# One attention and feed-forward kernel: queue and first turn reordered, and another order of constants, biases and roundings behind the last head

### Which function is being tuned?

```
xn = layernorm(x)
q = rms_norm(xn @ q_w + q_b) * nq_s                  # 16 heads of 128
k_img = rms_norm(ctx @ ki_w + ki_b) * nki_s;  v_img = ctx @ vi_w + vi_b
out = softmax(q k^T / sqrt(128)) v                   # the text part of the context is empty
x = x + out @ o_w + o_b
h = bf16(layernorm(bf16(layernorm(x))) * ln_w + ln_b)
h = bf16(quant(h) @ quant(W1)^T + b1)                # quant: 8 bits, one exponent for 32 values
h = bf16(gelu(h))
h = bf16(quant(h) @ quant(W2)^T + b2)
x = x + bf16(bf16(layernorm(x)) + h)
```

### What was edited?

Six things are done. In the order of the queue, the load of W1 moves from the first quarter of the first turn into the second, behind the transposes of the inputs and probabilities there, and so do the spread factors of that quarter; the store of the block late_z moves behind the transposes of the last pair of heads. In the first turn, the key factors of the first block of the second tile are taken one slot later, and the weights are rounded and turned in other slots. Behind the last head, two of the four group constants of d = 1 to 4 lie in a PSUM bank. The fp32 product of the identity with a bias row becomes two fp16 products of a matrix of 1/128 with the high and low parts of the bias. The rounding of d = 4 moves to VectorE, and roundings, late_b's end and small results come in another order. The last block's three small steps are all VectorE's.

```
@@ -719,7 +719,7 @@
             return context_of(k, b.first, u)
 
         W_STEPS, W_PIECES, W_COLS = 4, 8, 512
-        W_SLOTS, W_TURN_SLOTS = tuple(range(5, 13)), (10, 11, 14, 15)
+        W_SLOTS, W_TURN_SLOTS = (5, 6, 7, 8, 9, 11, 13, 15), (10, 11, 17, 18)
 
         def weight_raw(i):
 
@@ -764,7 +764,7 @@
 
         LAST = n_blocks - BLOCKS - 1
         GROUPS = ((0, 1), (1, 3), (3, 5))
-        ON_DVE = 2
+        ON_DVE = (2, 4)
         late_z, late_a, late_b = Item(LAST - 3), Item(LAST - 2), Item(LAST - 1)
         late_turn, last_pair, last_head = Item(n_tiles - 2), Item(n_pairs - 1), Item(n_heads - 1)
 
 
+        rows_bank = k["bank"][3]
+
         def d_gconst_of(i, d):
             per = FF // GROUP
-            return gy[:, 256 + i * per:256 + (i + 1) * per] if d == 0 else gram_row[:, (4 * i + d - 1) * per:(4 * i + d) * per]
+            if d == 0:
+                return gy[:, 256 + i * per:256 + (i + 1) * per]
+            if i < 2:
+                return rows_bank[:, (6 + 2 * (d - 1) + i) * per:(7 + 2 * (d - 1) + i) * per]
+            return gram_row[:, (4 * i + d - 1) * per:(4 * i + d) * per]
 
         def d_up_of(d):
+
+        q_parts, q_spare = q_h[:].rearrange("p a b t -> p (a b t)"), q_l[:].rearrange("p a b t -> p (a b t)")
+        b1_h, b1_l = q_parts[:, 0:FF], q_parts[:, FF:2 * FF]
+        b2_h, b2_l = q_spare[:, 0:DIM], q_spare[:, DIM:2 * DIM]
+        mean_of_rows = k_h[:, 0:P]
 
         def d_top_of(d):
             per = FF // GROUP
@@ -916,9 +928,15 @@
 
                 def body(turn):
                     for u in range(BLOCKS):
-                        spread_factors(*block_of(turn, u, 3))
+                        if turn.first > 0 or u > 1:
+                            spread_factors(*block_of(turn, u, 3))
                         turn_inputs(*block_of(turn, u, 4))
                         turn_probs(at_tile(turn, 8, 2 * u - 1))
+                        if turn.first == 0 and u == 1:
+                            sp.wait_ge(wo_lo, 4)
+                            sp.dma_start(late[0].rearrange("p (a n) -> p a n", n=DIM),
+                                         k["W1"].rearrange("(a p) n -> p a n", p=P)).then_inc(w_loaded[1], 16)
+                            spread_factors(*block_of(turn, u, 3))
                         turn_mid(block_of(turn, u, -7)[0])
                         if turn.first == 0 and u == 2:
                             sp.wait_ge(w_done, W_PIECES // 2)
@@ -930,23 +948,23 @@
                             sp.dma_start(late[1].rearrange("p (a n) -> p a n", n=FF),
                                          k["W2"].rearrange("(a p) n -> p a n", p=P)).then_inc(w_loaded[0], 16)
                             turn_probs(Item(0))
-                            sp.wait_ge(wo_lo, 4)
-                            sp.dma_start(late[0].rearrange("p (a n) -> p a n", n=DIM),
-                                         k["W1"].rearrange("(a p) n -> p a n", p=P)).then_inc(w_loaded[1], 16)
                         if u > 0 or turn.first > 0:
                             turn_probs(at_tile(turn, 8, 2 * u))
                         b, _, v = block_of(turn, u, -7)
-                        if b.exists(n_blocks):
+                        if b.exists(n_blocks) and b.first != late_z.first:
                             need(sp, y_done, b, n_blocks)
                             sp.dma_start(out_rows[bass.ds(b.value * P, P), :], y_out[:, v % 2, :]).then_inc(stored[v % 2], 16)
 
                 turns(sp, body)
                 turn_probs(last_pair)
-                for b in (late_a, late_b):
+                for b in (late_z, late_a, late_b):
                     need(sp, y_done, b, n_blocks)
                     sp.dma_start(out_rows[b.value * P:(b.value + 1) * P, :], y_out[:, b.value % 2, :]).then_inc(stored[b.value % 2], 16)
                 for d in range(BLOCKS + 1):
-                    sp.wait_ge(d_y, d + 1)
+                    if d < BLOCKS:
+                        sp.wait_ge(d_y, d + 1)
+                    else:
+                        sp.wait_ge(d_res, d + 2)
                     sp.dma_start(out_rows[(LAST + d) * P:(LAST + d + 1) * P, :], d_ring(d)).then_inc(d_stored, 16)
                 for u in range(2):
...
@@ -1176,8 +1194,11 @@
                             gram_block(ahead, u)
                         if s == 1:
                             ff_up(fresh + -1, 1)
+                        if late_slot(turn, j) == 4:
+                            key_factors(Item(BLOCKS))
                         if s == 3:
-                            key_factors(ahead)
+                            if late_slot(turn, j) != 3:
+                                key_factors(ahead)
                             ff_down(fresh + -2, fresh + -1)
                         if turn.first == n_tiles - 1 and j == 11:
                             d_turn_in(0)
@@ -1220,6 +1241,11 @@
                     if q == 1 and heads[-1] == QUAD - 1:
                         mm.then_inc(d_omm, 1)
 
+                def row_bias(dst, high, low):
+                    pe.wait_ge(d_rows, 5)
+                    for i, part in enumerate((high, low)):
+                        pe.matmul(dst, mean_of_rows, part, start=i == 0, stop=False)
+
                 def d_up_bias(d, half):
                     if d == 1:
                         pe.wait_ge(av_lo, n_heads)
@@ -1228,7 +1254,7 @@
                     if d >= 3:
                         pe.wait_ge(d_upo, 2 * (d - 2) + half + 1)
                     cols = slice(half * 512, (half + 1) * 512)
-                    pe.matmul(d_up_bank(d, half)[:], ident[:], b1_row[:, cols], start=True, stop=False)
+                    row_bias(d_up_bank(d, half)[:], b1_h[:, cols], b1_l[:, cols])
 
                 def d_up_half(d, half):
                     pe.wait_ge(d_hT, group_of(d) + 1)
@@ -1261,13 +1287,17 @@
                     mm.then_inc(d_tmid, 1)
 
                 def d_down(d):
-                    pe.wait_ge(d_gT, d + 1)
+                    if d == 0:
+                        pe.wait_ge(d_gT, 1)
                     if d == 1:
+                        need(pe, up_done, late_b, n_blocks, 2)
+                    if d == 2:
                         need(pe, out_step, late_b, n_blocks, OUT_STEPS, 1)
-                    if d >= 2:
+                    if d >= 3:
                         pe.wait_ge(d_dn, d)
                     dst = d_down_bank(d)[:, 0:DIM]
-                    pe.matmul(dst, ident[:], b2_row[:], start=True, stop=False)
+                    row_bias(dst, b2_h, b2_l)
+                    pe.wait_ge(d_gT, d + 1)
                     for c in range(FC):
                         mm = pe.matmul(dst, d_act_of(d)[:, c * P:(c + 1) * P], w2T[:, c, :], start=False, stop=c == FC - 1)
                     mm.then_inc(d_fl2, 1)
@@ -1284,7 +1314,7 @@
                     if half == 1:
                         need(pe, up_done, late_b, n_blocks, 2, 1)
                     cols = slice(half * 512, (half + 1) * 512)
-                    pe.matmul(bank_ff[:], ident[:], b1_row[:, cols], start=True, stop=False)
+                    row_bias(bank_ff[:], b1_h[:, cols], b1_l[:, cols])
                     for c in range(KC):
                         mm = pe.matmul(bank_ff[:], h_T[:, c * P:(c + 1) * P], w1T[:, c, cols], start=False, stop=c == KC - 1)
                     mm.then_inc(fl1_mm, 1)
@@ -1294,14 +1324,14 @@
                     if b.first == LAST - 2:
                         pe.wait_ge(scored, n_pairs)
                     else:
-                        need(pe, up_done, late_b, n_blocks, 2)
+                        pe.wait_ge(d_dn, 2)
                     for c in range(FC):
                         mm = pe.transpose(bank_m[:].bitcast(BF16)[:, c * P:(c + 1) * P], src[:, c * P:(c + 1) * P], ident_b[:])
                     mm.then_inc(ft2_mm, 1)
 
                 def late_down(b, bank_m):
                     pe.wait_ge(gT_done, late_count(b))
-                    pe.matmul(bank_m[:, 0:DIM], ident[:], b2_row[:], start=True, stop=False)
+                    row_bias(bank_m[:, 0:DIM], b2_h, b2_l)
                     for c in range(FC):
                         mm = pe.matmul(bank_m[:, 0:DIM], g_T[:, c * P:(c + 1) * P], w2T[:, c, :], start=False, stop=c == FC - 1)
                     mm.then_inc(fl2_mm, 1)
@@ -1335,15 +1365,17 @@
                 d_up_both(1)
                 d_up_both(2)
                 d_turn_mid(0)
+                d_biases(3)
+                d_turn_in(2)
                 d_down(0)
-                d_turn_in(2)
-                d_biases(3)
                 d_up_both(3)
+                d_biases(4)
+                d_up_both(4)
+                d_turn_mid(1)
+                d_down(1)
                 late_turn_mid(late_b, b_quant, bank_ff)
                 late_down(late_b, bank_ff)
-                d_biases(4)
-                d_up_both(4)
-                for d in range(1, BLOCKS + 1):
+                for d in range(2, BLOCKS + 1):
```

(86 more changed lines are left out.)

90 lines of the change are left out of this document (54 added, 36 removed).

### What does the profiler show before the change?

The page is one execution under the profiler, slowest core; times in us unless marked ns, Lnnn a source line. Parts: engine busy times, 40 slices in busy tenths (PEclk is TensorE's granted clock), DMA queues, the critical chain, the costliest instruction groups (busy, mean ns, idle before and its releaser), DMA issues.

```text
span 1061.2 us, 25159 instructions
## 1 busy us (share of the span) xinstructions
PE 1004.2 (95%) x9625; PEld 675.3 (64%) x9679; DVE 886.2 (84%) x2066; ACT 562.1 (53%) x852; POOL 671.8 (63%) x786
## 2 busy tenths in 40 slices
PE   7878999999999999999999999999999999999575
PEld 6644666666666666666666666666666666656443
DVE  5886887778889888898888898888988888887594
ACT  3533455446555555555565555556555655556144
POOL 3143763467777777777777767777777756565455
PEclk9998999999999999999999999999999999999879
DMA  9333333332334433433434334334333333322201
GB/s 357 126 90 88 63 63 63 62 60 48 68 73 73 72 75 62 78 74 62 78 68 69 70 74 73 69 68 78 69 69 73 57 55 56 56 51 42 40 0 35
DMA packets 221942, 77.19 MB, mean 73 GB/s; under 512 B 202928, under 2 KB 218880, under 8 KB 221312
## 3 DMA queue, kind: packets, MB, share of 16 engines
q1 hardware_dynamic: 221664, 75.54, 34.5%
q10 hardware_dynamic: 160, 0.04, 0.0%
HBM read 22.06 MB, written 4.19 MB: 25 GB/s over the span
## 4 chain that ended last, share of the span: by engine, by line
PE 80%; DVE 7%; POOL 3%; issue 2%; DMA 1%; ACT 1%; SPq 0%; POOLq 0%; DVEq 0%
PE bank L963 29%; PE bank L1014 14%; PE bank L1049 14%; PE bank L1000 8%; PE bank L1032 7%; PE bank L1073 3%; PE bank L1145 2%; PE bank L1135 2%; PE bank L1116 0%; DVE k_l L1982 0%; PE bank L1217 0%; DVE gram_row L2114 0%; DMA odd_h<-gy 0%; DVE q_l L1954 0%; DVE gy L2057 0%
## 5 line engine op out<-in xcount | busy, mean ns | idle before, releaser
L1361 ACT ACTIVATE q_h<-bank,vecs 128x512 f16<-128x512 f32 x128 | 87.9, 687 | 205.5 <-PE bank L963 205.5
L2001 DVE SCALAR_TENSOR_TENSOR a_l<-bank,vecs,a_h 128x512 f16<-128x512 f32 x124 | 92.9, 749 | 72.0 <-ACT a_h L1395 72.0
L1049 PE MATMUL bank<-wo_h,a_h 128*128 128x256 f16 x480 | 130.8, 273 | 1.3 <-issue 1.1
L1049 PE MATMUL bank<-wo_h,a_l 128*128 128x256 f16 x480 | 130.8, 273 | 0.0
L1049 PE MATMUL bank<-wo_l,a_h 128*128 128x256 f16 x480 | 130.8, 273 | 0.0
L1597 POOL TENSOR_TENSOR scores<-scores,row_max 128x512 f32<-128x512 f32 x63 | 65.7, 1042 | 95.6 <-DVE row_max L1976 95.6
L1608 POOL TENSOR_TENSOR scores<-scores,row_inv 128x512 f32<-128x512 f32 x63 | 65.7, 1042 | 73.2 <-DVE row_inv L2007 73.1
L1032 PE MATMUL bank<-p_T,v_h 128*128 128x128 f16 x1024 | 100.4, 220 | 12.0 <-issue 12.0
L1383 ACT ACTIVATE k_h<-bank,vecs 128x512 f16<-128x512 f32 x128 | 87.5, 684 | 38.3 <-PE bank L963 38.2
L1982 DVE SCALAR_TENSOR_TENSOR k_l<-bank,vecs,k_h 128x512 f16<-128x512 f32 x128 | 95.3, 745 | 14.4 <-ACT k_h L1383 14.4
L1032 PEld LDWEIGHTS bank<-p_T,v_h 128*128 128x128 f16 x1024 | 83.2, 99 | 34.8 <-issue 13.5
(11 more groups left out here) (380 smaller groups left out, 3177.7 us busy)
## 6 DMA issues: line engine op xcount, KB each, us to landing
x_ring<-in_x_dram SPq DMA_DIRECT2D x32, 128.0 KB, 2.4
inputs<-in_ctx_dram SPq DMA_DIRECT2D x30, 128.0 KB, 2.1
out_dram<-y_out SPq DMA_DIRECT2D x27, 128.0 KB, 1.7
raw_k<-in_L_xattn_ki_w_dram SPq DMA_DIRECT2D x4, 512.0 KB, 6.5
raw_q<-in_L_xattn_q_w_dram SPq DMA_DIRECT2D x4, 512.0 KB, 10.8
raw_v<-in_L_xattn_vi_w_dram SPq DMA_DIRECT2D x1, 2048.0 KB, 18.2
factors<-f_block SPq DMA_DIRECT2D x112, 16.0 KB, 1.8
x_ring<-in_L_xattn_nq_s_dram SPq DMA_DIRECT2D x1, 1024.0 KB, 10.5
```

The source lines that it names most:

```text
L1049: mm = pe.matmul(bank_o[:, 0:DIM], a[:, quad % 2, h, s * P:(s + 1) * P], w[:, head * DIM:(head + 1) * DIM], start=h == 0 and i == 0, stop= ...
L1361: act.activation(q_h[:, j % 2, :, half], product_bank(j, "q")[:].rearrange("p (b t) -> p b t", t=SEQ), ACT.Identity, bias=vecs[:, j:j + 1] ...
L2001: dve.scalar_tensor_tensor(a_l[:, (u - 1) % 2, s, :], product_bank(j, "a")[:], value_bias(j), a_h[:, (u - 1) % 2, s, :], ALU.add, ALU.subt ...
```

### How long did it take before?

| | before |
|---|---|
| median of three runs, us | 1058.81 |
| lowest and highest, us | 1058.54, 1059.77 |
| profiled execution: time, us | 1063.08 |
| profiled execution: span, us | 1061.2 |
| mean granted TensorE clock | 0.981 |
| TensorE busy | 1004.2 us (95%) |
| VectorE busy | 886.2 us (84%) |
| GpSimd busy | 671.8 us (63%) |
| ScalarE busy | 562.1 us (53%) |

### What did the forecast say?

TensorE was taken to bound the middle, left alone; the change acts at both ends, where TensorE waits. Gains of 6.5 us (last head), 4.5 (first turn) and 3.5 (behind it) sum to 14.5: 1044.3 us, within 1037.5 to 1052.

### Faster or slower?

The edit saved 0.74% of the run time.

| | before | after |
|---|---|---|
| median of five runs, us | 1058.81 | 1051.09 |
| lowest and highest, us | 1057.29, 1061.92 | 1049.84, 1053.61 |
| ratio, 95% interval | | 0.9926 [0.9905, 0.9948] |
| profiled execution: time, us | 1063.08 | 1051.6 |
| profiled execution: span, us | 1061.2 | 1049.8 |

The kernel is 7.7 us faster by the medians. The two profiled executions lie 11.4 us apart, as that of before was a long one. Stretches behind the last head are: in the traces of the same code they repeat to about 0.1 us, with one exception that is named where it occurs.

A forecast was written before the change was run, and what follows sets the result against it.

The forecast's parts named there:

- The side: Whole kernel: it becomes faster, chance 0.94, against 0.02 for the same and 0.04 for slower.
- The last head: Last pair's transposes, queued behind the store of late_z: they start 7.4 us earlier, counted as 6.5 us gained.
- the split of the biases: VectorE before the last values: estimated 2.5 us, using up most of its idle time there and a little more.
- The first turn: TensorE's waits for key factors and turned inputs, 3.9 us each: 1 us and 3.5 us gained, together 4.5 us.
- the first wait: First turn, TensorE's 3.9 us for key factors: mostly replaced by VectorE's own full queue, counted as 1 us gained.
- Behind the last head: VectorE's chain loses the 4.42 us wait and most of 1.83 us, gains roundings of about 2.4 us; net 3.5 us.
- The sentence on the other side: VectorE and GpSimd delay each other, late_b holds four serial blocks, moved W1 load stalls weight preparation: 1062 us.
- the bias before the wait shortens each: Serial ends of late_b and the last three blocks: each gets shorter, within the net 3.5 us; no own size.

### Why was the prediction right, and which step of it failed?

The forecast was 1044.3 us, within 1037.5 to 1052; 1051.09 was measured. The side held, the range held by 0.9 us, and the size was about half of the 14.5 us.

**The main cause of the gain is one store.** The DMA queue issues in program order, and a store that waited for GpSimd's result of an older block stood in front of the last pair's transposes. With that store alone moved behind them the kernel took 1050.14 us against 1060.76 beside it (ratio 0.9899 [0.9880, 0.9919]), and the trace of it is 9.8 us shorter from the last scores to the end.

**The last head, forecast 6.5 us, measured 7.35.** The forecast took the 7.4 us by which the transposes move, less a little for the split of the biases into fp16 parts on VectorE. Both numbers were off, in opposite directions, and that the sum came out close is luck. The store alone moved the first attention sum by 9.83 us, although the transposes moved by 7.46. TensorE no longer stood 10.3 us with nothing to do there; before, its granted clock was 0.50 (1.2 GHz) between 1000 and 1005 us, behind that idle time, and 0.84 in the five after. The Trainium skill, page "TensorE: Matmul & The Clock Gate", section "What's actually happening", says that the array's default is the throttled clock and activity releases it; by that rule, the trace agrees. From the first product of the last values to the first sum the same work took 7.06 us before and 4.81 us with the store alone moved, where the clock was 1.00; that makes up 2.25 of the 2.4 us. The split then took back 2.4 us: it was estimated at 2.5 us of work, mostly hidden, and took 3.7 us (988.64 to 992.31), as two of its operations ran long, 1.59 us for 1024 elements against the 1.22 of a like operation. With fp32 biases in the same places the first sum came 2.43 us sooner. The clock is not what held it: the low parts of the last values started 16.2 us behind the last scores in all three traces with the split, at either clock, and at 13.5 and 13.6 us in two without it.

**The first turn, forecast 4.5 us, measured 3 to 7.** The load of W1 now stands behind the transposes of the inputs in the queue, and the key factors come one slot later. Both named waits of TensorE, 3.9 us for the key factors and 3.9 us for the turned inputs, are gone. Waits for the low part of v, which VectorE makes, grew from 1.9 to 6.3 us; that fits the forecast that the first wait mostly turns into VectorE's own queue. With the first turn changed alone the kernel was 7.1 us faster by its ratio (0.9933 [0.9914, 0.9951]). In the whole change only 2.8 us are left for it, 7.8 us by the ratio less the 5.0 us of the end. The front part scatters between executions: in six traces with the new first turn the last scores start between 972.90 and 978.46 us. TensorE's granted clock differs there too: between 40 and 135 us it fell to 0.50 behind both waits in the trace of before, once in that of the whole change, and not at all in that of the first turn alone, whose code is the same up to there. So the size stays open within these bounds.

**Behind the last head: forecast 3.5 us gained, measured 2.3 us lost. This is the step that failed.** The forecast said that VectorE is the chain there, that its wait of 4.42 us for GpSimd and its slow constant of 1.83 us go, and that the ends of late_b and three blocks then bound the kernel; it closed with "Net I count 3.5 us". The first two came true: no constant of d = 1 to 4 takes over 0.20 us, and the wait is gone. But with the wait gone the end hung on another step. The new order put the last step of late_b's quantisation behind the constants of d = 3 and 4 and the rounding of d = 4, from 24.2 to 37.1 us behind the first sum, and late_b (an older block) stands in front of d = 2 on TensorE. So four blocks, each through a transpose, a copy and a product, start only there. TensorE had waited 6.0 us for that step, its granted clock was 0.50 (1.2 GHz) from 1023 to 1039 us, and late_b's product with W2 ended 2.4 us behind its copy where those of the blocks behind it needed 1.14. From such rows the low clock is estimated at about 2 us of this stretch; no run isolates it. The sentence on the other side named late_b's late end, and the sum had no term for it. What shows it: the same instructions with that step moved ahead of the constants, and with the clock as low over late_b's end, ended 48.93 us behind the first sum instead of 54.52, and the ratio to the kernel before was 0.9866 [0.9839, 0.9893] instead of 0.9926 [0.9905, 0.9948]. The rounding of d = 4, moved to VectorE, lay on the same path; with it back on GpSimd the step came 2.5 us sooner and the stretch was 52.29 us.

**The bias in fp16 parts.** The forecast said that "the bias before the wait shortens each" end. That was right: 2.61 us a block instead of 3.26. The fp16 form had no part in it, as fp32 biases at the same places gave 2.61 as well. The fp16 form shortened the stretch behind the first sum by 0.65 us in all and cost 2.4 ahead of it.

The sum by the traces: 9.8 us from the store, less 2.5 for the split (the first sum at 19.20 us behind the last scores instead of 16.72), less 2.3 for the part behind the first sum, is 5.0 us at the end of the program by the two traces; the rest of the 7.7 is the first turn's. With the whole part behind the last head left as before, the kernel was at 1048.32 us against 1060.76 (0.9867 [0.9846, 0.9888]).

### What carries over to other kernels?

In a queue that issues in order, look at what each waiting store stands in front of; here one store cost 9.8 us. Behind the last main loop, list the serial ends first (transpose, copy, product) and ask which single step releases the first of them: that step comes before any work that only fills time. Here the end moved with it nearly one for one (5.9 us sooner, 5.6 us gained), and the 4.42 us wait taken away elsewhere did not show while it stood late. Helper work such as a split of constants belongs where the engine truly idles (no run here tried another place), counted with its time beside a busy neighbour, and what a product can take ahead of a wait needn't be made cheaper.

### What did the runs show of the hardware that was not expected?

A VectorE sum of 128x256 bf16, both inputs and the output in SBUF, took 1.95 us once in the whole change, and its like took 0.28 or 0.29 us in the other four blocks. Timeline of VectorE and of GpSimd, after:
```profile
1024.63 1.95 DVE L2191 TENSOR_TENSOR inputs<-inputs 128x256 bf16<-128x256 bf16 x1
```
```profile
1024.53 1.91 POOL L1728 TENSOR_TENSOR wv_l<-wv_l,gy 128x1024 f32<-128x1024 f32 x1
```
It ends at 1026.58, right behind GpSimd's operation at 1026.44. The Trainium skill, page "SBUF — State Buffer", section "Who interferes with whom", says that GpSimd and VectorE share a port pair as an exclusive lock, and that a VectorE instruction with two SBUF inputs contends with a GpSimd instruction that reads SBUF; by that rule, the trace of this sum agrees. A 32-element constant with one input took 1.83 us before, beside a GpSimd operation of 1.91 us, and such constants took 0.20 us once their operands lay in PSUM, also while GpSimd was at work. Whether the place of the operands alone does this was not isolated by a run.
